# Two linear-attention layers: the q, v and k biases folded into column-centred weights that meet z + 1

## The chip, the cores and the metric

One core of one Trainium2 chip runs the whole program. TensorE (PE) multiplies matrices, VectorE (DVE), ScalarE (ACT) and GpSimd (POOL) work on tiles of 128 partitions, SyncE (SP) issues most of the transfers. Each engine runs its own list of instructions in order and waits on semaphores for the others. The metric is the device time of one execution in microseconds (us), the median of several runs.

## The reference

Two conditional linear-attention layers run over 16 sequences of 256 rows and 256 features. Layer 0 has 8 heads, layer 1 has 16; each has its own weights. Cut to what matters (layer 0; layer 1 sets masked keys to minus infinity and masked values to zero instead):

```python
xn = layernorm(x) * ln_w + ln_b
q = softmax((xn @ Wq + bq) per head, over the head's features)
k = softmax((xn @ Wk + bk + (1 - mask) * -1e6) per head, over the rows)
v = (xn @ Wv + bv) * mask
att = k^T v                      # per head
y = q att
scale, shift = split(silu(cond) @ W_emb + b_emb)
h = (layernorm(y) * ln2_w + ln2_b) * (1 + scale) + shift
x = x + silu(h) @ W_out + b_out
```

## The kernel before

The 16 sequences of the two layers make 32 items, numbered j. An item has a 256 by 256 tile of x, kept as two row tiles of 128 rows (T = 2) and, once transposed, as two column tiles (C = 2). All of x stays in SBUF, and a layer writes its result over it.

The items run through a pipeline written out by hand. A step starts item f (its statistics and z), turns and projects item tz one behind it, does q, k and v of item pr two behind, the attention of item aa three behind, and closes item o four behind. Each engine has a function `step` that lists its work in a fixed order; steps 0 to 5 and 16 to 21 are written out (static), steps 6 to 15 and 22 to 31 are loops with two steps in the body (there sequence numbers and semaphore values are registers), and `finish` drains the last four items.

The layernorm before the projections goes: DVE takes statistics of x (L790) and their mean and variance `x_mv` (L799). POOL's `x_scale` makes from them, with tiny instructions of 128x2, `x_ve` (L547, variance plus eps), `x_nm` (L548, minus the mean), `x_rstd` (L550, a power), and `x_shift` = `x_nm` * `x_rstd` (L552). ACT makes z = x * `x_rstd` + `x_shift` (L433), PE transposes z into `ps_zk` (L1103), ACT makes `z_hi`, the half-precision part (L345), DVE the rest, `z_lo` (L806). The weights are split in the same way into `w_hi` and `w_lo`, so a product takes three matmuls of 16-bit numbers: PE makes k (L1118, twelve matmuls of 256 columns for an item) and q and v together (L1135, two times six matmuls of 512 columns).

The biases enter in two places. For q and v a seventh matmul (L1139) in each group adds a row: `bias_sel` picks the two rows of `bias_hi_lo`, which hold ln_b @ W + b as a half-precision number and its rest. For k, POOL adds the column `ck` (ln_b @ Wk + bk) to the mask row `m_row` (L571, `k_add`, two instructions of 128x256 for an item), and DVE adds `k_add` to the product (`k_shift`, L816). The mask rows come by a transfer per item on SP's queue, which waits until `k_add` has used the buffer.

After x_scale, POOL adds the output's bias to x for item aa (L616, `x_plus`, 128x512), copies the columns for FiLM and the mask (`ab_col`, L592, `v_mask`, L583), and then makes `k_add`. Later in the step `y_normalise` does the small chain again for y and writes half of the normalised y (`y_z`, L603). DVE's list for a step is: z_lo, the attention's scaling (`att_e`, L860), the shift of q by its maximum (L837), the gate `g` (L917, silu's product of two tiles in SBUF), the second half's maximum and shift, `g_lo` (L923, what g's half-precision part leaves), `y_n`, the statistics of y, the residual that closes item o (L931, `x_all` from `ps_eo` and `x_plus`), `k_shift`, the statistics of x, a maximum of q, and `x_mv` for the next item.

At the start the weights of layer 0 are split (ACT L325, DVE L717) and the biases' rows computed (PE L1060 and L1075, DVE L741, ACT L332, DVE L747). Layer 1's are done in steps 3 and 4, its FiLM columns in step 18.

Of the kernel before, what the change touches and what calls it, by code (L numbers as in the profile page):

```python
# [20 lines left out]
P = 128  # L21
# [15 lines left out]
MASK1 = 1.0e30  # L37
BIG = 3.0e38
# [28 lines left out]
def two_layers(nc, x, cond_t, mask0_row, mask1_row, mask0_col, mask1_col, identity, indicators,  # L67
# [18 lines left out]
    with ctx:  # L86
# [9 lines left out]
        def sem(name):  # L96
# [18 lines left out]
        ln_b = [sb(f"ln_b{l}", [P, C * P]) for l in range(L)]  # L115
        ck = [sb(f"ck{l}", [P, C]) for l in range(L)]
        bias_hi_lo = [sb(f"bias_hi_lo{l}", [P, 2 * D], F16) for l in range(L)]
        bias_row = sb("bias_row", [64, 2 * D])
        bias_sel = sb("bias_sel", [P, P], F16)
# [17 lines left out]
        m_row, k_add = pair("m_row", [P, S]), pair("k_add", [P, C * S])  # L137
# [39 lines left out]
        neg_half_made, sel_cleared, sel_made, ind_made, block_mask_made = map(  # L177
            sem, ("neg_half_made", "sel_cleared", "sel_made", "ind_made", "block_mask_made"))
# [5 lines left out]
        k_done, k_add_ready, k_neg_ready, ek_ready = map(sem, ("k_done", "k_add_ready", "k_neg_ready", "ek_ready"))  # L184
# [57 lines left out]
        def _(sp):  # L242
# [58 lines left out]
        def _(act):  # L301
# [17 lines left out]
            def weights_high(l):  # L319

                W = 3 * D
                act.wait_ge(lnw_ready, l + 1)
                act.wait_ge(w_in_s[l], 16)
                for c in range(C):
                    nc.scalar.activation(part(w_hi[l], c, W), part(w_raw[l], c, W), ACT.Copy,  # L325
                                         scale=lnw[l][:, c:c + 1]).then_inc(w_hi_made, 1)

            def row_biases_high(l):

                act.wait_ge(rows_made, l + 1)  # L330
                act.wait_ge(sel_made, 1)
                nc.scalar.activation(bias_hi_lo[l][0:64, :], bias_row[:, :], ACT.Copy, scale=W_SCALE)\  # L332
                  .then_inc(rows_hi_made, 1)
# [116 lines left out]
            def step(s):  # L450
# [24 lines left out]
                if s.static and s.front == 0:  # L475
                    weights_high(0)
                    cond_half_tanh()
                if s.static and s.front == 1:
                    row_biases_high(0)
                if s.static and s.front == 2:  # L480
                    out_weights_high(0)
                if s.static and s.front == 3:
                    weights_high(1)
                    row_biases_high(1)
# [43 lines left out]
        def _(pool):  # L528
# [15 lines left out]
            def scale_and_shift(a, mv, ve, nm, rstd, shift, powered, done):  # L544
# [6 lines left out]
                pool.wait_ge(powered, 2 * j + 2)  # L551
                pool.tensor_tensor(shift[p][:, :], nm[p][:, :], rstd[p][:, :], ALU.mult).then_inc(done, 1)  # L552

            def x_scale(a):
# [5 lines left out]
                scale_and_shift(a, x_mv, x_ve, x_nm, x_rstd, x_shift, x_powered, x_shift_ready)  # L560

            def k_addend(a):

                j, p = a.index, a.parity
                if a.starts_layer:
                    pool.wait_ge(ck_ready, a.layer + 1)
# [54 lines left out]
            def step(s):  # L621
# [10 lines left out]
                if f.exists:  # L632
                    k_addend(f)
# [21 lines left out]
        def _(dve):  # L655
# [3 lines left out]
            def constants():  # L659
# [39 lines left out]
            def ln_bias(l):  # L699

                dve.wait_ge(col_in, 16)
                for c in range(C):
                    b = col[:, COLUMNS * l + 2 + c:COLUMNS * l + 3 + c]
                    last = vec.tensor_copy(ln_b[l][:, c * P:(c + 1) * P], b.to_broadcast([P, P]))
                last.then_inc(ln_b_ready, 1)
# [19 lines left out]

            def k_bias(l, bank):

                dve.wait_ge(ck_done, l + 1)
                vec.tensor_tensor(ck[l][:, :], bank[:, 0:C], col[:, COLUMNS * l + 4:COLUMNS * l + 6], ALU.add)\
                   .then_inc(ck_made, 1)  # L730
                dve.wait_ge(ck_made, l + 1)
                vec.tensor_scalar(ck[l][:, :], ck[l][:, :], QKV_SCALE, None, ALU.mult).then_inc(ck_ready, 1)

            def row_biases(l, bank):

                dve.wait_ge(rows_done, l + 1)
# [72 lines left out]
            def k_shift(a):  # L809
# [4 lines left out]
                wait_apart(dve, a, (k_done, j + 1), (k_add_ready, j + 1), *free)  # L814
# [556 lines left out]
```

## Time and profile before

| | |
|---|---|
| median of 3 runs | 350.72 us (350.33 to 350.96) |
| span of the profiled execution | 348.4 us |
| outside the span, median less span | 2.3 us |
| PE busy | 324.6 us (93% of the span) |
| PE weight loads busy | 250.1 us (72%) |
| DVE busy | 277.7 us (80%) |
| ACT busy | 263.6 us (76%) |
| POOL busy | 193.7 us (56%) |

The busy times are of one execution; a run's device time is its span and what lies outside it. PE's matmuls overlap, so the starts of consecutive matmuls tell their price better than their durations do. In a timeline a row gives start, duration, engine, line, operation, tile written and tiles read, and in square brackets the idle time ahead of it with what ended it. A row that ends with x2 stands for two instructions.

### The profile page before, as it was taken

What the parts mean: (1) busy time and instruction counts of PE and PEld (TensorE: products, weight loads), DVE (VectorE), ACT (ScalarE), POOL (GpSimd) and SP (SyncE); (2) the same over time, 40 slices, a digit from 0 to 9 for tenths busy, and PEclk for the clock granted to TensorE, in tenths of its full rate; (3) what the DMA queues carried; (4) which work ended last, traced back from release to release, by engine and by line L of the source; (5) the groups of instructions that cost most, each with busy time, mean ns of one, the idle gap of its engine ahead of it and who ended that gap; (6) DMA issues with size and microseconds to landing.
All of it is one profiled execution on the core that took longest, in us unless ns stands there. A gap on an engine that the chain in (4) does not pass through costs nothing.

```text
span 348.4 us, 8324 instructions
## 1 busy us (share of the span) xinstructions
PE 324.6 (93%) x2328; PEld 250.1 (72%) x2328; DVE 277.7 (80%) x903; ACT 263.6 (76%) x587; POOL 193.7 (56%) x460
## 2 busy tenths in 40 slices
PE   2689999999999999999999999999999999998844
PEld 2347777877777788778878778777788777776632
DVE  4455799888888888897889888889888888866742
ACT  4235767888777877777868888888898988877650
POOL 1252656666666666666464866666666666623160
PEclk9969999999999999999999999999999999999976
DMA  6699000000000001000000011111111111100001
GB/s 219 220 382 328 24 18 4 28 8 7 15 15 15 15 15 15 15 15 18 14 4 17 0 47 47 41 39 33 24 45 45 45 45 45 45 33 31 31 2 60
DMA packets 16567, 18.05 MB, mean 52 GB/s; under 512 B 1761, under 2 KB 14753, under 8 KB 16545
## 3 DMA queue, kind: packets, MB, share of 16 engines
q1 hardware_dynamic: 15280, 17.12, 15.3%
q10 hardware_dynamic: 1264, 0.66, 0.7%
q8 instruction: 10, 0.16, 0.2%
q14 instruction: 13, 0.10, 0.1%
HBM read 13.55 MB, written 4.23 MB: 51 GB/s over the span
## 4 chain that ended last, share of the span: by engine, by line
PE 86%; DVE 5%; DMA 3%; POOL 2%; issue 2%; ACT 1%; SPq 0%; POOLq 0%; DVEq 0%
PE ps_qv L1135 24%; PE ps_eo L1248 12%; PE ps_zk L1118 11%; PE ps_att L1193 9%; PE ps_y L1212 8%; PE ps_qy L1228 4%; PE ps_qv L1139 4%; PE ps_eo L1168 4%; PE ps_zk L1103 4%; PE ps_qy L1152 4%; DMA m1r<-in_mask_row 1%; DMA m_row<-mask_rows 1%; PE ps_y L1089 1%; PE ps_att L1089 1%; POOL x_plus L616 1%
## 5 line engine op out<-in xcount | busy, mean ns | idle before, releaser
L1135 PE MATMUL ps_qv<-w_hi,z_hi 128*128 128x512 f16 x128 | 49.3, 385 | 4.0 <-DVE bias_hi_lo L747 4.0
L547 POOL TENSOR_SCALAR y_ve<-y_mv 128x2 f32<-128x2 f32 x32 | 6.5, 202 | 81.6 <-DVE y_mv L910 81.6
L1135 PE MATMUL ps_qv<-w_lo,z_hi 128*128 128x512 f16 x128 | 49.3, 385 | 0.0
L1135 PE MATMUL ps_qv<-w_hi,z_lo 128*128 128x512 f16 x128 | 49.3, 385 | 0.0
L806 DVE SCALAR_TENSOR_TENSOR z_lo<-ps_zk,z_hi 128x512 f16<-128x512 f32 x32 | 22.0, 688 | 24.3 <-ACT z_hi L345 24.3
L616 POOL TENSOR_TENSOR x_plus<-x_all,row_b 128x512 f32<-128x512 f32 x32 | 40.7, 1271 | 0.6
L433 ACT ACTIVATE z<-x_all,x_shift,x_rstd 128x256 f32 (+1 forms) x64 | 34.5, 586 | 6.9 <-POOL x_shift L552 6.9
L1248 PE MATMUL ps_eo<-wo_hi,g_hi 128*128 128x256 f16 x128 | 36.0, 282 | 3.5 <-DVE x_all L931 1.7
L1212 PEld LDWEIGHTS ps_y<-att_e,eq_t 128*128 128x128 f32 x256 | 33.8, 190 | 6.1 <-issue 2.1
L1248 PE MATMUL ps_eo<-wo_hi,g_lo 128*128 128x256 f16 x128 | 36.1, 282 | 0.0
L1248 PE MATMUL ps_eo<-wo_lo,g_hi 128*128 128x256 f16 x128 | 36.1, 282 | 0.0
L1212 PE MATMUL ps_y<-att_e,eq_t 128*128 128x132 f32 (+1 forms) x256 | 34.7, 279 | 1.3 <-issue 1.3
L1118 PE MATMUL ps_zk<-z_hi,w_hi 128*128 128x256 f16 x128 | 35.3, 276 | 0.0
L1118 PE MATMUL ps_zk<-z_lo,w_hi 128*128 128x256 f16 x128 | 35.2, 275 | 0.0
L1118 PE MATMUL ps_zk<-z_hi,w_lo 128*128 128x256 f16 x128 | 35.2, 275 | 0.0
L571 POOL TENSOR_SCALAR k_add<-m_row,ck 128x256 f32<-128x256 f32 x64 | 30.2, 480 | 8.7 <-DMA m_row<-mask_rows 8.7
L392 ACT ACTIVATE h<-ps_qy,ab_col 128x256 f32<-128x256 f32 x64 | 32.7, 569 | 2.6 <-PE ps_qy L1228 2.6
L401 ACT ACTIVATE y_z<-y_n,y_shift,y_rstd 128x256 f32<-128x256 f32 x32 | 19.2, 599 | 20.1 <-POOL y_shift L552 20.1
L354 ACT ACTIVATE eq_t<-ps_qy 128x512 f32<-128x512 f32 x32 | 18.8, 588 | 19.7 <-PE ps_qy L1152 19.7
L372 ACT ACTIVATE ek<-k_neg,k_neg_max 128x256 f32<-128x256 f32 x64 | 31.5, 494 | 0.0
L917 DVE SCALAR_TENSOR_TENSOR g<-th,h 128x512 f32<-128x512 f32 x32 | 28.0, 874 | 3.8 <-ACT th L408 3.5
L826 DVE TENSOR_REDUCE q_max<-ps_qv 128x8 f32<-128x256 f32 (+1 forms) x64 | 26.3, 411 | 4.7 <-PE ps_qv L1135 4.7
(100 smaller groups left out, 899.5 us busy)
## 6 DMA issues: line engine op xcount, KB each, us to landing
m_row<-mask_rows SPq DMA_DIRECT2D x32, 128.0 KB, 3.1
out<-x_all SPq DMA_DIRECT2D x16, 256.0 KB, 2.2
x_all<-in_x SPq DMA_DIRECT2D x1, 2560.0 KB, 13.2
wemb<-in_w_emb SPq DMA_DIRECT2D x2, 1024.0 KB, 9.2
w_raw<-in_w_in SPq DMA_DIRECT2D x2, 768.0 KB, 6.6
x_all<-in_x SPq DMA_DIRECT2D x1, 1024.0 KB, 6.5
row_b<-in_rows SPq DMA_DIRECT2D x2, 384.0 KB, 7.1
x_all<-in_x ACTq DMA_DIRECT2D x2, 256.0 KB, 4.4
```

Source lines behind the costliest of these rows:

```text
L372: last = nc.scalar.activation(part(ek[p], c), part(k_neg[p], c), ACT.Exp, scale=-1.0, bias=k_neg_max[p][:, c:c + 1], accum_out=k_sum[p][:, ...
L392: last = nc.scalar.activation(part(h[p], c), part(ps_qy, c), ACT.Identity, scale=ab_col[p][:, 2 * c:2 * c + 1], bias=ab_col[p][:, 2 * c + ...
L433: last = nc.scalar.activation(part(z[p], t), x_all[:, bass.ds(a.sequence * N + t * D, D)], ACT.Identity, scale=x_rstd[p][:, t:t + 1], bias ...
L571: last = pool.tensor_scalar(part(k_add[p], c), m_row[p][:, :], ck[a.layer][:, c:c + 1], 1.0, ALU.add, ALU.mult)
L616: pool.tensor_tensor(x_plus[p][:, :].rearrange("p (t f) -> p t f", t=T), x_all[:, bass.ds(a.sequence * N, N)].rearrange("p (t f) -> p t f" ...
L826: vec.tensor_reduce(q_max[p][:, t * 16:t * 16 + HEADS[l]], q, AX_X, ALU.max).then_inc(q_max_ready, 1)
L917: vec.scalar_tensor_tensor(g[p][:, :], th[p][:, :], 1.0, h[p][:, :], ALU.add, ALU.mult).then_inc(g_ready, 1)
L1118: last = mm(part(ps_zk, d), w[l][:, c * W + d * P:c * W + (d + 1) * P], part(zz[p], c), start=(n == 0), stop=(n == 3 * C - 1))
L1135: last = mm(ps_qv[t][:, :], zz[p][:, c * S + t * P:c * S + (t + 1) * P], w[l][:, c * W + D:(c + 1) * W], start=(n == 0), stop=(n == 3 * C ...
L1193: last = mm(part(ps_att, c, P), left[p][:, tile], right[p][:, tile], start=(t == 0), stop=(t == T - 1))
L1212: last = mm(part(ps_y[t], c, E), eq_t[p][:, c * S + t * P:c * S + (t + 1) * P], part(att_e[l][p], c, E), start=True, stop=True)
L1248: last = mm(part(ps_eo, t), gg[p][:, c * S + t * P:c * S + (t + 1) * P], part(w[l], c), start=(n == 0), stop=(n == 3 * C - 1))
```

## The change

Since z has mean zero over the features of a row, adding one and the same row to all rows of a weight matrix leaves z @ W as it was, while (z + 1) @ W gains the column sums of W. The change uses that: `x_shift` becomes `x_nm` * `x_rstd` + 1, so that ACT writes z + 1, and each layer's weights are replaced, in place in `w_raw`, by ln_w * W + row, the row being such that the column sums are the bias. PE makes the rows (`k_row_products`, `qv_row_products`) from `fold` (ln_b - ln_w, spread over 128 columns) and `w_raw`, and for k from `kb` (bk, spread) and the identity; DVE adds the row to the scaled weights (`full_weights`), ACT takes the half-precision part (`weights_high`), DVE the rest (`low_weights`). The matmuls of L1139, the tiles `bias_hi_lo`, `bias_sel`, `ck` and `k_add` and POOL's L571 are gone, `k_shift` reads `m_row` itself, and SP's next mask row waits for `k_neg` of the item that had the buffer.

```diff
                     if not m.first_two:
-                        sp.wait_ge(k_add_ready, j - 1)
+                        sp.wait_ge(k_neg_ready, j - 1)
...
-            def scale_and_shift(a, mv, ve, nm, rstd, shift, powered, done):
+            def scale_and_shift(a, mv, ve, nm, rstd, shift, powered, done, plus=0.0):
...
                 pool.tensor_tensor(rstd[p][:, :], ve[p][:, :], neg_half[:, :], ALU.pow).then_inc(powered, 1)
-                pool.wait_ge(powered, 2 * j + 2)
-                pool.tensor_tensor(shift[p][:, :], nm[p][:, :], rstd[p][:, :], ALU.mult).then_inc(done, 1)
+                if plus:
+                    wait_apart(pool, a, (powered, 2 * j + 2))
+                    for t in range(T):
+                        last = pool.tensor_scalar(shift[p][:, t:t + 1], nm[p][:, t:t + 1], rstd[p][:, t:t + 1], plus,
+                                                  ALU.mult, ALU.add)
+                else:
+                    pool.wait_ge(powered, 2 * j + 2)
+                    last = pool.tensor_tensor(shift[p][:, :], nm[p][:, :], rstd[p][:, :], ALU.mult)
+                last.then_inc(done, 1)
...
-            def k_addend(a):
...
-                free = [] if a.first_two else [(k_neg_ready, j - 1)]
-                wait_apart(pool, a, (m_row_in[p], 8 * (j - p) + 16), *free)
-                for c in range(C):
-                    last = pool.tensor_scalar(part(k_add[p], c), m_row[p][:, :], ck[a.layer][:, c:c + 1], 1.0,
-                                              ALU.add, ALU.mult)
-                last.then_inc(k_add_ready, 1)
...
+            def full_weights(l, first, n, row, full):
 
                 W = 3 * D
                 for c in range(C):
+                    w = w_raw[l][:, c * W + first:c * W + first + n]
+                    vec.scalar_tensor_tensor(w, w, lnw[l][:, c:c + 1], row, ALU.mult, ALU.add).then_inc(full, 1)
+
+            def low_weights(l, first, n, high, ready):
+
+                W = 3 * D
+                for c in range(C):
+                    dve.wait_ge(high, C * l + c + 1)
+                    w = slice(c * W + first, c * W + first + n)
+                    last = vec.tensor_tensor(w_lo[l][:, w], w_raw[l][:, w], w_hi[l][:, w], ALU.subtract)
+                last.then_inc(ready, 1)
...
+                vec.scalar_tensor_tensor(qv_row[:, :], row_b[l][:, 0:2 * D], W_SCALE / D, bank[:, :], ALU.mult, ALU.add)\
+                   .then_inc(qv_row_made, 1)
+                dve.wait_ge(qv_row_made, l + 1)
+                full_weights(l, D, 2 * D, qv_row[:, :], wqv_full)
...
                 if s.static and s.front == 3:
                     out_weights(0)
-                    row_biases(1, ps_att)
+                    qv_weights(1, ps_att)
                 if s.static and s.front == 4:
-                    row_biases_low(1)
-                    k_bias(1, ps_att)
-                    layer_weights(1)
+                    k_weights(1, ps_att)
                 if s.static and s.front == 5:
 
                     dve.wait_ge(x_in[3], 16)
+                    qv_weights_low(1)
+                    k_weights_low(1)
...
+                for c in range(C):
+                    mm(bank[:, 0:D], part(fold[l], c, P), w_raw[l][:, c * W:c * W + D], start=(c == 0), stop=False)
                 for d in range(C):
...
+                    last = mm(bank[:, d * P:(d + 1) * P], part(kb[l], d, P), ident[:, :], start=False, stop=(d == C - 1))
+                last.then_inc(k_rows_done, 1)
...
                     for zz, w in ((z_hi, w_hi), (z_hi, w_lo), (z_lo, w_hi)):
                         last = mm(ps_qv[t][:, :], zz[p][:, c * S + t * P:c * S + (t + 1) * P],
                                   w[l][:, c * W + D:(c + 1) * W], start=(n == 0), stop=(n == 3 * C - 1))
-                        if n == 0:
-
-                            mm(ps_qv[t][:, :], bias_sel[:, :], bias_hi_lo[l][:, :], start=False, stop=False)
                         n += 1
```

POOL, in the loop of layer 0, from the power that makes `x_rstd` on; the rows without a tile are the register work and waits of the loop. Before:

```order
L550 TENSOR_TENSOR x_rstd<-x_ve,neg_half 128x2 [waits x_powered]
L551 REGISTER_ALU
L552 TENSOR_TENSOR x_shift<-x_nm,x_rstd 128x2 [waits x_powered]
L616 ISA [waits x_new,x_stats_ready]
L616 TENSOR_TENSOR x_plus<-x_all,row_b 128x512
L592 ISA [waits h_ready]
L592 COPY ab_col<-item_col 128x4
L581 REGISTER_ALU
L583 ISA [waits v_ready]
L583 COPY v_mask<-item_col 128x2
L571 TENSOR_SCALAR k_add<-m_row,ck 128x256 [waits k_neg_ready,m_row_in1]
```

After:

```order
L547 TENSOR_TENSOR x_rstd<-x_ve,neg_half 128x2 [waits x_powered]
L207 REGISTER_ALU
L551 TENSOR_SCALAR x_shift<-x_nm,x_rstd 128x1 [waits x_powered]
L551 TENSOR_SCALAR x_shift<-x_nm,x_rstd 128x1
L607 ISA [waits x_new,x_stats_ready]
L607 TENSOR_TENSOR x_plus<-x_all,row_b 128x512
L583 ISA [waits h_ready]
L583 COPY ab_col<-item_col 128x4
L572 REGISTER_ALU
L574 ISA [waits v_ready]
L574 COPY v_mask<-item_col 128x2
```

The one instruction that wrote `x_shift` has become two of half its width, the register work ahead of it now carries a wait of its own (`wait_apart`), and nothing stands behind `v_mask`, where `k_add` stood.

DVE, in static step 1, between the last of the mask's columns (`item_col`) and the first `k_shift` (L816 before, L807 after, written as ISA). Before:

```order
L694 TENSOR_SCALAR item_col0<-m0c 128x16
L695 TENSOR_SCALAR item_col1<-m1c 128x16
L741 TENSOR_TENSOR bias_row<-ps_att,row_b0 64x512 [waits rows_in0,rows_done]
L747 SCALAR_TENSOR_TENSOR bias_hi_lo0<-bias_row,bias_hi_lo0 32x512 [waits rows_hi_made]
L816 ISA k_neg0,k_neg_max0<-ps_zk,k_add0 128x256 [waits k_add_ready,k_done]
```

After:

```order
L677 TENSOR_SCALAR item_col1<-m1c 128x16
L728 SCALAR_TENSOR_TENSOR qv_row<-row_b0,ps_att 128x512 [waits rows_in0,qv_rows_done]
L702 SCALAR_TENSOR_TENSOR w_raw0<-w_raw0,lnw0,qv_row 128x512 [waits qv_row_made]
L702 SCALAR_TENSOR_TENSOR w_raw0<-w_raw0,lnw0,qv_row 128x512
L710 TENSOR_TENSOR w_lo0<-w_raw0,w_hi0 128x512 [waits wqv_high] x2
L807 ISA k_neg0,k_neg_max0<-ps_zk,m_row0 128x256 [waits m_row_in0,k_done]
```

Where two instructions made the two rows of `bias_hi_lo`, there are now five: the row of q and v, two halves of the full weights, and two of `w_lo`, the last two waiting for ACT's half-precision weights; layer 0's `w_lo` for k is made earlier, in step 0.

## Rows read from the trace of the kernel before

**Rows 1.** The page, the chain that ended last, by engine.

```profile
PE 86%; DVE 5%; DMA 3%; POOL 2%; issue 2%; ACT 1%; SPq 0%; POOLq 0%; DVEq 0%
```

**Rows 2.** Windows: length, busy us of PE, PEld, DVE, ACT, POOL; clock, DMA.

```profile
70.11:154.85 84.74, 84.74 (x632) 66.32 (x630) 73.94 (x244) 68.48 (x154) 54.08 (x127) 1.00 0.05 14
206.95:301.27 94.32, 94.32 (x702) 73.87 (x700) 82.28 (x260) 84.01 (x191) 59.98 (x140) 1.00 0.14 42
```

**Rows 3.** Timeline of POOL, one item of layer 0's loop: start, us, what.

```profile
99.50 0.55 POOL L603 TENSOR_SCALAR y_z<-y_n,y_rstd,y_shift 128x256 f32<-128x256 f32 x1 [0.19 <-POOL y_shift L552]
100.31 0.19 POOL L547 TENSOR_SCALAR x_ve<-x_mv 128x2 f32<-128x2 f32 x1 [0.26 <-DVE x_mv L799]
100.56 0.19 POOL L548 TENSOR_SCALAR x_nm<-x_mv 128x2 f32<-128x2 f32 x1
100.83 0.69 POOL L550 TENSOR_TENSOR x_rstd<-x_ve,neg_half 128x2 f32<-128x2 f32 x1
101.60 0.19 POOL L552 TENSOR_TENSOR x_shift<-x_nm,x_rstd 128x2 f32<-128x2 f32 x1
101.85 1.27 POOL L616 TENSOR_TENSOR x_plus<-x_all,row_b 128x512 f32<-128x512 f32 x1
...
103.83 0.93 POOL L571 TENSOR_SCALAR k_add<-m_row,ck 128x256 f32<-128x256 f32 x2
```

**Rows 4.** Timeline of DVE, the same item.

```profile
99.92 0.24 DVE L799 BATCH_NORM_AGGREGATE x_mv<-x_stats 128x2 f32<-128x6 f32 x2
...
102.87 0.81 DVE L917 SCALAR_TENSOR_TENSOR g<-th,h 128x512 f32<-128x512 f32 x1
...
104.57 0.73 DVE L923 SCALAR_TENSOR_TENSOR g_lo<-g,g_hi 128x512 f16<-128x512 f32 x1
...
109.38 0.24 DVE L799 BATCH_NORM_AGGREGATE x_mv<-x_stats 128x2 f32<-128x6 f32 x2
```

**Rows 5.** Timeline, one item of layer 1's loop, POOL's row and DVE's.

```profile
255.13 1.28 POOL L616 TENSOR_TENSOR x_plus<-x_all,row_b 128x512 f32<-128x512 f32 x1
...
255.93 1.02 DVE L917 SCALAR_TENSOR_TENSOR g<-th,h 128x512 f32<-128x512 f32 x1
...
257.94 0.64 DVE L923 SCALAR_TENSOR_TENSOR g_lo<-g,g_hi 128x512 f16<-128x512 f32 x1
```

**Rows 6.** Timeline of PE, one product of layer 0's loop.

```profile
101.93 0.38 PE L1139 MATMUL ps_qv<-bias_hi_lo,bias_sel 128*128 128x512 f16 x1
102.14 0.38 PE L1135 MATMUL ps_qv<-w_lo,z_hi 128*128 128x512 f16 x1
```

**Rows 7.** Timeline of PE and DVE at the start.

```profile
8.86 3.62 PE L1060 MATMUL ps_att<-w_raw,ln_b 128*128 128x512 f32 x4
...
18.64 0.61 PE L1135 MATMUL ps_qv<-w_hi,z_hi 128*128 128x512 f16 x1 [4.03 <-DVE bias_hi_lo L747]
19.04 0.63 PE L1139 MATMUL ps_qv<-bias_hi_lo,bias_sel 128*128 128x512 f16 x1
...
10.35 1.94 DVE L717 SCALAR_TENSOR_TENSOR w_lo<-w_raw,lnw,w_hi 128x768 f16<-128x768 f32 x2
```

**Rows 8.** Windows: 18.60 to 24.20, the granted clock third from the end.

```profile
18.60:24.20 5.60, 5.56 (x16) 2.56 (x17) 3.03 (x12) 1.50 (x6) 2.81 (x15) 0.50 1.03 384
```

**Rows 9.** Timeline of PE in the last 48 us, behind a pause.

```profile
316.73 0.28 PE L1248 MATMUL ps_eo<-wo_hi,g_hi 128*128 128x256 f16 x1 [1.42 <-DVE g_lo L923]
316.85 0.27 PE L1248 MATMUL ps_eo<-wo_lo,g_hi 128*128 128x256 f16 x1
```

**Rows 10.** Timeline of POOL and DVE at the start, layer 0.

```profile
23.82 0.20 POOL L552 TENSOR_TENSOR x_shift<-x_nm,x_rstd 128x2 f32<-128x2 f32 x1
23.96 0.18 POOL L583 COPY v_mask<-item_col 128x2 f32<-128x2 f32 x1
...
44.73 0.68 DVE L917 SCALAR_TENSOR_TENSOR g<-th,h 128x512 f32<-128x512 f32 x1
```

**Rows 11.** Waits of 156.65 to 197.0: total us, times, longest.

```profile
DVE x_all L931 <- PE ps_eo L1248: 2.7, 3, 1.6
```

More of the change, by code:

```diff
@@ L37 @@
 MASK1 = 1.0e30
+Z_PLUS = 1.0
 BIG = 3.0e38
@@ L114, in two_layers @@
         wo_lo = [sb(f"wo_lo{l}", [P, C * D], F16) for l in range(L)]
[L115 to L119, printed above, removed]
+        fold = [sb(f"fold{l}", [P, C * P]) for l in range(L)]
+        kb = [sb(f"kb{l}", [P, C * P]) for l in range(L)]
+        qv_row = sb("qv_row", [P, 2 * D])
         cond = sb("cond", [P, EC * B])
@@ L317, in cond_half_tanh, with weights_high, k_weights_high, qv_weights_high @@
                 nc.scalar.activation(cond_tanh_half[:, :], cond[:, :], ACT.Tanh, scale=0.5).then_inc(cond_tanh, 1)
-            def weights_high(l):
+            def weights_high(l, first, n, full, high):
                 W = 3 * D
-                act.wait_ge(lnw_ready, l + 1)
-                act.wait_ge(w_in_s[l], 16)
                 for c in range(C):
[L325 to L333, printed above, removed]
+                    act.wait_ge(full, C * l + c + 1)
+                    nc.scalar.activation(w_hi[l][:, c * W + first:c * W + first + n],
+                                         w_raw[l][:, c * W + first:c * W + first + n], ACT.Copy).then_inc(high, 1)
+            def k_weights_high(l):
+                weights_high(l, 0, D, wk_full, wk_high)
+            def qv_weights_high(l):
+                weights_high(l, D, 2 * D, wqv_full, wqv_high)
             def out_weights_high(l):
@@ L559, in x_scale @@
                 wait_apart(pool, a, (x_stats_ready, j + 1), *free)
-                scale_and_shift(a, x_mv, x_ve, x_nm, x_rstd, x_shift, x_powered, x_shift_ready)
-            def k_addend(a):
-                j, p = a.index, a.parity
-                if a.starts_layer:
-                    pool.wait_ge(ck_ready, a.layer + 1)
-                free = [] if a.first_two else [(k_neg_ready, j - 1)]
-                wait_apart(pool, a, (m_row_in[p], 8 * (j - p) + 16), *free)
-                for c in range(C):
-                    last = pool.tensor_scalar(part(k_add[p], c), m_row[p][:, :], ck[a.layer][:, c:c + 1], 1.0,
-                                              ALU.add, ALU.mult)
-                last.then_inc(k_add_ready, 1)
+                scale_and_shift(a, x_mv, x_ve, x_nm, x_rstd, x_shift, x_powered, x_shift_ready, Z_PLUS)
             def v_columns(a):
@@ L813, in k_shift @@
                 free = [] if a.first_two else [(ek_ready, j - 1)]
-                wait_apart(dve, a, (k_done, j + 1), (k_add_ready, j + 1), *free)
+                wait_apart(dve, a, (k_done, j + 1), (m_row_in[p], 8 * (j - p) + 16), *free)
                 for c in range(C):
-                    last = vec.tensor_tensor_reduce(out=part(k_neg[p], c), in0=part(ps_zk, c), in1=part(k_add[p], c),
+                    last = vec.tensor_tensor_reduce(out=part(k_neg[p], c), in0=part(ps_zk, c), in1=m_row[p][:, :],
                                                     scale=-1.0 / QKV_SCALE, scalar=BIG, op0=ALU.add, op1=ALU.min,
@@ L951, in step @@
                     block_masks()
-                    k_bias(0, ps_y[0])
-                if s.static and s.front == 1:
-                    layer_weights(0)
+                    k_weights(0, ps_y[0])
+                    k_weights_low(0)
                 if aa.exists:
@@ L1059, in row_bias_products, with k_row_products @@
                 for c in range(C):
-                    last = mm(bank[:, :], ln_b[l][:, c * P:(c + 1) * P], w_raw[l][:, c * W + D:(c + 1) * W],
+                    last = mm(bank[:, :], part(fold[l], c, P), w_raw[l][:, c * W + D:(c + 1) * W],
                               start=(c == 0), stop=(c == C - 1))
-                last.then_inc(rows_done, 1)
-            def k_bias_products(l, bank):
+                last.then_inc(qv_rows_done, 1)
+            def k_row_products(l, bank):
                 if l:
@@ L1070, in k_bias_products @@
                     pe.wait_ge(w_in_s[l], 16)
[L1072 removed]
+                    pe.wait_ge(fold_ready, L)
+                    pe.wait_ge(const_in, 32)
+                for c in range(C):
+                    mm(bank[:, 0:D], part(fold[l], c, P), w_raw[l][:, c * W:c * W + D], start=(c == 0), stop=False)
                 for d in range(C):
[L1074 to L1077 removed]
+                    last = mm(bank[:, d * P:(d + 1) * P], part(kb[l], d, P), ident[:, :], start=False, stop=(d == C - 1))
+                last.then_inc(k_rows_done, 1)
             def film_products(l, bank, first, parts):
```

111 lines of the change are left out of this document (44 added, 67 removed).

## The prediction

> **What bounds it now.** I first read the chain that ended last, which gives PE 86% [rows 1], and then PE's share of the two loops, which is all of them: 84.74 of 84.74 us and 94.32 of 94.32, at a granted clock of 1.00 [rows 2]. Both say PE. But matmuls overlap, so a busy PE can also be one that is fed just in time; in the same rows its weight loads fill 66.32 of 84.74 us (78%), while DVE fills 73.94 (87%). So I looked for a closed loop whose pieces add up to the period, on the other engines.
>
> There is one, through POOL and DVE. Take one item of layer 0. `x_mv` ends at 99.92 + 0.24 = 100.16 [rows 4]. POOL answers at 100.31, goes through `x_ve`, `x_nm`, `x_rstd` and `x_shift`, and starts `x_plus` at 101.85 [rows 3]: 1.69 us. `x_plus` takes 1.27 and ends at 103.12. The gate `g` on DVE starts at 102.87 and ends at 103.68, 0.56 behind `x_plus` [rows 4]. In layer 1 the gate starts 0.80 behind the start of `x_plus` instead of 1.02, takes 1.02 instead of 0.81, and again ends 0.54 behind the end of `x_plus` (256.41 to 256.95) [rows 5]; at the start, with no `x_plus` beside it, it takes 0.68 [rows 10]. So the gate, which reads two tiles in SBUF, stands still until POOL's `x_plus` is through. From the gate's end DVE works 5.94 us to the next end of `x_mv`, at 109.62 [rows 4]. 1.69 + 1.27 + 0.56 + 5.94 = 9.46, which is the period from 100.16 to 109.62 without a remainder. Whatever delays `x_plus` by a nanosecond lengthens each item by one; what PE sheds in the loops buys nothing there.
>
> `k_add` holds `g_lo` in the same way: `k_add` ends at 103.83 + 0.93 = 104.76 [rows 3], `g_lo` at 105.30, and it takes 0.73 in layer 0 but 0.64 in layer 1, where it comes a little later [rows 4, 5].
>
> **The change part by part.** The profiled execution has 348.4 us of span and 2.3 outside it, 350.7 together, so its rows stand for the median of 350.72.
>
> *The small chain on POOL.* Between `x_rstd` and `x_plus` stands one more tiny instruction, and a wait of its own. The wait: from the end of an instruction to the next that depends on it the idle time is 0.08 where the wait rides on the instruction (100.83 + 0.69 = 101.52 to 101.60) and 0.19 where it stands apart, as ahead of `y_z` [rows 3]. That is +0.11 in the loops, nothing in the static steps. The instruction: nothing in the trace multiplies 128x1 with a column and adds. The nearest rows are `x_ve` to `x_nm`, two of its kind, 0.25 apart [rows 3], and `x_shift` to `v_mask`, 0.14 apart [rows 10]; as some of it can lie under the register work ahead of `x_plus` I take 0.19, a tiny instruction's duration. Together 0.30 for each item. The low end is 0.14 (the wait free, the instruction at 0.14); the high end 0.52 (0.11, 0.25, and 0.08 more for each of the two, as `y_z` with two columns takes 0.55 and one `k_add` with one column 0.93 / 2 = 0.47 [rows 3]).
>
> *`k_add` gone.* `g_lo` falls from 0.73 to layer 1's 0.64, -0.09 an item in layer 0; in layer 1 nothing. The rest of the 0.93 on POOL hides under POOL's wait for y.
>
> *Loops.* Steps 6 to 15 are ten items at 0.30 - 0.09: +2.1. Steps 22 to 31 are taken as nine periods at 0.30: +2.7. Two static periods ahead of them, without the wait, 0.19: +0.4. Sum +5.2, with ends 10 x 0.05 + 11 x 0.14 = +2.0 and 10 x 0.43 + 11 x 0.52 = +10.0.
>
> *The bias matmuls.* Each costs 0.21 to 0.22 (101.93 to 102.14) [rows 6]. They count only where PE is late. From 156.65 to 197.0 it is: DVE waits three times for `ps_eo`, 2.7 us in all [rows 11], behind the FiLM products of layer 1. Some three to four of the eight bias matmuls there stand ahead of the last such wait: -0.7 (0 to -1.7). In `finish`, where PE drains four items, I take four of eight: -0.9 (0 to -1.7).
>
> *The start.* Before, PE stands still for 4.03 us ahead of its first q and v product at 18.64, until the bias rows are split [rows 7]. After, the same product waits for the full weights. The transfer of `w_raw` sets the start of the first rows as before; by 3.62 us for four passes of 512 columns [rows 7], 0.9 each, their four passes of 256 and four of 128 come to 2.7, and z's turning and the q and v rows (3.62 again) end near 14.2. DVE then makes the row and two halves, some 0.65 each (1.94 / 2 for 768 columns [rows 7], two thirds of it), ACT one more half, DVE the last rest: 14.2 + 4 x 0.65 + 0.65 + handovers = 17.7. That is -0.9. Behind the pause the first product's matmuls start 0.40 apart [rows 7], twice the 0.21 of the loop, and the granted clock is 0.50 up to 24.2 [rows 8]: that is the lower level, 1.2 GHz. The new pause is shorter, 1 to 2 us (PE now has the k products, twelve matmuls, ahead of it). Behind a pause of 1.42 us near the end PE came back at 0.12 a matmul of 256 columns, its full pace [rows 9]. So I take it that the clock stays at 2.4 GHz: ten wide matmuls and four turnings at half price, less what they then wait for `k_neg`, and two bias matmuls gone at 0.40, some -3.0, and three more bias matmuls up to step 4, -0.6. Against it: layer 1's weights pass DVE twice, full and rest, where a pass of all columns took 1.94 [rows 7] and the two bias rows went with it; I estimate 1 us more and count 1.3 with the locks and handovers. Sum -3.2, with ends -4.5 (that work hidden) and, if the clock falls all the same, -1.0.
>
> *Transfers.* SP's next mask row now waits for `k_neg` of an item instead of its `k_add`, so layer 1's weights and the later x, which stand behind it on the queue, are issued later at the start. The work of steps 1 and 2 covers that, and in the loops a row is asked for a whole period ahead. I cost it at nothing; without that cover PE would stand in step 3 for as long as `w_raw` of layer 1 is late, and the start's gain would go first.
>
> **Sum.** +5.2 - 0.7 - 0.9 - 3.2 = +0.4: 350.7 + 0.4 = **351.1 us**. A loss in the loops is about paid by a gain at the start.
>
> **The rivals.** *PE is the bound after all.* Then all 64 bias matmuls count at 0.215, -13.8, and it ends at 337. For it: rows 1 and 2. Against it: the loop closes without a remainder through POOL and DVE. The Trainium skill's page "Perfetto Trace Analysis", section "Identifying the Most-Contended Engine", holds matmul busy time to be no good measure and asks for the busy share of weight loads; by that DVE's 87% stands above PE's 78% and nothing comes of the matmuls, which this case's trace agrees with. Chance 0.04.
>
> *The gate gets in first.* If `x_plus` starts more than 0.80 later in layer 1 (1.02 in layer 0), the gate is through before it and falls to 0.68, and `x_plus` waits instead. The small chain would have to grow by well over my 0.52; the gate then saves 0.13 and 0.34 an item on today's ends: 350.7 - 1.3 - 3.1, and -4.8 outside the loops, 341.5. The Trainium skill's page "SBUF — State Buffer", section "Who interferes with whom", has the pair of ports that DVE and GpSimd share as an exclusive lock, held by whoever starts first; the rows of `g` and `x_plus` agree. Chance 0.03.
>
> *The tiny instruction hides.* With 0.14 an item the loops cost +2.0 and the whole comes to 350.7 + 2.0 - 4.8 = 347.9, faster. For it: the 0.14 of rows 10 and the register work it can lie under. Against it: the 0.19 and 0.25 of rows 3. Chance 0.12.
>
> *The clock falls in the new pause.* Then the start gives back 1.0 and not 3.2: 353.3, slower by 0.7%. For it: the old pause did that. Against it: rows 9. It decides if the pause is nearer 4 us than 1.4. Chance 0.19.
>
> **How the numbers follow.** A run of this kernel tells 0.2%, 0.7 us, from no change. The forecast case has 0.62; with some 1.5 us to either side of 351.1 it is faster 0.14, the same 0.22, slower 0.26. The clock case adds 0.18 to slower and 0.01 to the same, the hidden instruction 0.11 to faster and 0.01 to the same, the other two 0.07 to faster: faster 0.32, same 0.24, slower 0.44. For the range the ends of the terms are put together as if independent: downwards 3.2 (loops), 1.0 and 0.8 (matmuls), 1.4 (start) make 3.7; upwards 4.8, 0.7, 0.9, 2.2 make 5.4. Cut to 8 in 10, that is 347.8 to 354.8; the forecast case's own range is 349.6 to 352.6.
>
> **What would show it.** The periods between ends of `x_mv`: 9.46 goes to some 9.65 in layer 0 and up by 0.3 in layer 1; `x_shift` two rows, the first with 0.19 idle ahead of it; `g` still ends 0.55 behind `x_plus`; `g_lo` 0.64 in both layers; PE with idle time for `y_z` in the loops. The first q and v product near 17.7, its matmuls 0.21 apart. I am wrong if the loops' period falls below 9.4 (then PE was the bound, or the gate got in first), if `x_plus` follows `x_rstd` with less than 0.4 or more than 0.85, or if the first q and v product comes later than 18.6.

## The result and the profile after

| | before | after |
|---|---|---|
| median | 350.57 us (350.33 to 350.96, 4 runs) | 353.88 us (353.00 to 355.06, 4 runs) |
| ratio | | 1.0098 (1.0065 to 1.0131) |
| span of the profiled execution | 348.4 us | 351.2 us |

The changed kernel is 1% slower. A second set of six runs, on another chip beside eleven of before, gave 354.01 to 350.71, ratio 1.0107 (1.0062 to 1.0152). The page of the changed kernel, busy time by engine and the chain that ended last:

```profile
PE 315.7 (90%) x2264; PEld 241.7 (69%) x2264; DVE 288.2 (82%) x908; ACT 263.0 (75%) x589; POOL 177.5 (51%) x428
...
DVE 35%; PE 31%; POOL 14%; issue 13%; ACT 4%; DMA 1%; POOLq 1%; DVEq 0%; ACTq 0%
```

Against [rows 1] PE's share of the chain has fallen from 86% to 31%, and DVE and POOL have taken 49%. PE is still busy for 90% of the span, though 64 matmuls are gone.

Where the 2.8 us of span come from is read from the ends of `x_mv`, stretch by stretch (item numbers from 0; each number is a difference of two ends in the two traces):

| stretch | before | after | change | predicted |
|---|---|---|---|---|
| start, to item 6 | 62.42 | 60.99 | -1.43 | -3.2 |
| layer 0's loop, items 6 to 16 | 94.22 | 96.85 | +2.63 | +2.1 |
| FiLM stretch, 16 to 20 | 40.36 | 39.54 | -0.81 | -0.7 |
| static, 20 to 22 | 18.54 | 18.89 | +0.35 | +0.4 |
| layer 1's loop, 22 to 31 | 85.13 | 87.89 | +2.76 | +2.7 |
| drain, from item 31 | 47.73 | 47.03 | -0.69 | -0.9 |

The table is of one execution of each kernel. A second trace of the changed kernel (e10 below) gives 61.23 in the first row and 47.75 in the last, and the other four within 0.05. The drain's -0.69 is therefore no firm gain: in e10 the granted clock is 0.50 from 339.5 us to PE's last matmul, in the table's trace it was back at 1.00 from 343.4 to 346.6.

One item of layer 0's loop on POOL, to hold against [rows 3]:

```profile
99.89 0.19 POOL L544 TENSOR_SCALAR x_ve<-x_mv 128x2 f32<-128x2 f32 x1 [0.24 <-DVE x_mv L790]
...
100.42 0.69 POOL L547 TENSOR_TENSOR x_rstd<-x_ve,neg_half 128x2 f32<-128x2 f32 x1
101.29 0.51 POOL L551 TENSOR_SCALAR x_shift<-x_nm,x_rstd 128x1 f32<-128x1 f32 x2 [0.18 <-POOL x_rstd L547]
101.75 1.27 POOL L607 TENSOR_TENSOR x_plus<-x_all,row_b 128x512 f32<-128x512 f32 x1
```

and on DVE, against [rows 4]:

```profile
99.50 0.24 DVE L790 BATCH_NORM_AGGREGATE x_mv<-x_stats 128x2 f32<-128x6 f32 x2
...
102.51 1.07 DVE L908 SCALAR_TENSOR_TENSOR g<-th,h 128x512 f32<-128x512 f32 x1
...
104.47 0.64 DVE L914 SCALAR_TENSOR_TENSOR g_lo<-g,g_hi 128x512 f16<-128x512 f32 x1
...
109.19 0.24 DVE L790 BATCH_NORM_AGGREGATE x_mv<-x_stats 128x2 f32<-128x6 f32 x2
```

`x_shift` is now two instructions, 0.18 idle ahead of the first where there was 0.08. `x_rstd` ends at 101.11 (100.42 + 0.69) and `x_plus` starts 0.64 later, not 0.33 as in [rows 3] (before, this gap is 0.25 and 0.33 in turn, after it is 0.64 in every item). The gate has grown from 0.81 to 1.07 and still ends 0.56 behind `x_plus` (103.02 to 103.58). The period from `x_mv` to `x_mv` is 9.69. `g_lo` has fallen from 0.73 to 0.64, as without `k_add`.

The waits of the same loop, 70 to 148 us (total us, times, longest):

```profile
...
PEld ps_qy L1215 <- POOL y_z L594: 2.9, 8, 0.4
...
PE ps_eo L1235 <- DVE g_lo L914: 2.2, 8, 0.3
...
POOL x_shift L551 <- POOL x_rstd L547: 1.4, 8, 0.2
```

PE, which had no such rows, now waits for `y_z` and for `g_lo` in every item: the time that the bias matmuls gave back has turned into waiting.

### The profile page after: what moved, and what is told of

It is laid out like the page before. It is cut to its first block, busy times and chain, and to the rows that moved or that the text cites. A ratio compares the mean times of both kernels' runs of the same rounds, so it can differ in the third digit from the quotient of the medians.

```text
span 351.2 us, 8165 instructions
## 1 busy us (share of the span) xinstructions
PE 315.7 (90%) x2264; PEld 241.7 (69%) x2264; DVE 288.2 (82%) x908; ACT 263.0 (75%) x589; POOL 177.5 (51%) x428
## 4 chain that ended last, share of the span: by engine, by line
DVE 35%; PE 31%; POOL 14%; issue 13%; ACT 4%; DMA 1%; POOLq 1%; DVEq 0%; ACTq 0%
PE ps_att L1180 8%; POOL y_rstd L547 5%; PE ps_qv L1125 5%; DVE q_sub L828 5%; PE ps_qy L1215 5%; DVE y_stats L893 5%; DVE y_n L884 5%; DVE g L908 5%; DVE g_lo L914 5%; POOL y_z L594 4%; PE ps_eo L1235 4%; DVE q_max L817 3%; PE ps_zk L1109 2%; DVE y_rsum L872 2%; DVE y_mv L901 2%
## 5 line engine op out<-in xcount | busy, mean ns | idle before, releaser
L908 DVE SCALAR_TENSOR_TENSOR g<-th,h 128x512 f32<-128x512 f32 x32 | 37.9, 1183 | 3.9 <-ACT th L405 3.7
L412 ACT ACTIVATE g_hi<-g 128x512 f16<-128x512 f32 x32 | 20.1, 630 | 13.8 <-DVE g L908 13.6
L444 ACT ACTIVATE v<-ps_qv,v_mask 128x256 f32<-128x256 f32 x64 | 29.3, 457 | 1.1 <-DVE q_sub L828 1.1
```

Source lines behind the costliest of these rows:

```text
L444: nc.scalar.activation(part(v[p], t), ps_qv[t][:, D:2 * D], ACT.Copy, scale=v_mask[p][:, t:t + 1])\
L908: vec.scalar_tensor_tensor(g[p][:, :], th[p][:, :], 1.0, h[p][:, :], ALU.add, ALU.mult).then_inc(g_ready, 1)
```

## The experiments

**e1: the two-instruction `x_shift` alone.** The kernel before gets the changed kernel's small chain, with 0 added.

```diff
-                pool.wait_ge(powered, 2 * j + 2)
-                pool.tensor_tensor(shift[p][:, :], nm[p][:, :], rstd[p][:, :], ALU.mult).then_inc(done, 1)
...
+                    wait_apart(pool, a, (powered, 2 * j + 2))
+                    for t in range(T):
+                        last = pool.tensor_scalar(shift[p][:, t:t + 1], nm[p][:, t:t + 1], rstd[p][:, t:t + 1], plus,
+                                                  ALU.mult, ALU.add)
...
```

> The kernel before, with x_shift made by two instructions of 128x1 and a wait of their own as in the changed kernel, but with 0 added instead of 1; nothing else is changed, so the bias matmuls and k_add stay. Loop theory (x_plus sets the gate, the gate sets the next x_mv): x_plus follows the end of x_rstd after 0.64 us instead of 0.25 or 0.33, so every item of the loops is 0.35 longer, 10 x 0.35 + 9 x 0.35 = 6.7, and about 1 in the static steps: 358 us, periods 9.76 in layer 0 and 9.79 in layer 1. Rival (PE sets the pace, and the changed kernel lost its time elsewhere): x_plus has slack, under 1 us more, below 351.7.

Measured: 357.46 us (5 runs), ratio 1.0211 (1.0182 to 1.0239). DVE in an item of layer 0's loop:

```profile
102.30 0.24 DVE L806 BATCH_NORM_AGGREGATE x_mv<-x_stats 128x2 f32<-128x6 f32 x2
...
105.17 1.20 DVE L924 SCALAR_TENSOR_TENSOR g<-th,h 128x512 f32<-128x512 f32 x1
...
107.27 0.73 DVE L930 SCALAR_TENSOR_TENSOR g_lo<-g,g_hi 128x512 f16<-128x512 f32 x1
...
112.07 0.24 DVE L806 BATCH_NORM_AGGREGATE x_mv<-x_stats 128x2 f32<-128x6 f32 x2
```

The period is 9.77, and `g_lo` keeps its 0.73. Two instructions of 0.27 us where there was one of 0.19, and a wait of their own, cost 6.7 us on an engine that is busy for 57% of the span. The loop theory stands.

**e2: the bias matmuls alone.** They are taken from the kernel before, the q and v biases left out of the result.

```diff
-                        if n == 0:
-                            mm(ps_qv[t][:, :], bias_sel[:, :], bias_hi_lo[l][:, :], start=False, stop=False)
```

> The kernel before without the 64 bias matmuls, so the q and v biases are left out of the result; the bias rows are still made and waited for. Loop theory: the periods stay at 9.41 and 9.44; two matmuls at the low clock at the start (-0.8), three more up to step 4 (-0.6), the FiLM stretch (-0.7) and the drain (-0.7) come off: about 347.8. Rival (PE sets the pace): 64 x 0.215 = 13.8 off, 337, periods near 9.0.

Measured: 346.48 us (6 runs), ratio 0.9892 (0.9858 to 0.9926). DVE in an item of layer 0's loop:

```profile
97.76 0.24 DVE L799 BATCH_NORM_AGGREGATE x_mv<-x_stats 128x2 f32<-128x6 f32 x2
...
100.63 0.89 DVE L917 SCALAR_TENSOR_TENSOR g<-th,h 128x512 f32<-128x512 f32 x1
...
107.22 0.24 DVE L799 BATCH_NORM_AGGREGATE x_mv<-x_stats 128x2 f32<-128x6 f32 x2
```

The period is 9.46 here and 9.38 in the next item, as before. What 64 matmuls gave is 2.1 us up to item 6, 0.9 in the FiLM stretch, 0.3 in the static steps and 2.0 in the drain by the traces, and 0.2 or less in the 19 items of the loops. (The traced execution is the fastest of the six, 344.80, so this adds up to 5.5 where the medians differ by 4.3.) The start and the drain gave more than the 1.4 and 0.7 that I had expected of them.

**e3: the fold without the 1.** The changed kernel with `x_shift` in one instruction again, so the biases are left out.

```diff
-                scale_and_shift(a, x_mv, x_ve, x_nm, x_rstd, x_shift, x_powered, x_shift_ready, Z_PLUS)
+                scale_and_shift(a, x_mv, x_ve, x_nm, x_rstd, x_shift, x_powered, x_shift_ready)
```

> The changed kernel with x_shift made by one instruction as before and no 1 added, so z meets the folded weights without the 1 and the biases are left out of the result. Loop theory: x_plus follows x_rstd after 0.25 or 0.33 again, periods of 9.41 less g_lo's 0.09 = 9.32 in layer 0 and 9.42 in layer 1: 353.9 - 10 x 0.36 - 9 x 0.34 - 1 = 346. Rival (the folded weights, the mask row's wait or the missing PE work cost the time): it stays near 353, under 1.5 us gained.

Measured: 344.54 us (6 runs), ratio 0.9833 (0.9802 to 0.9864). The periods are 9.33 in layer 0, before's less `g_lo`'s 0.09, and 9.43 in layer 1, nearly before's. So all else in the change, the missing bias matmuls (4.3 by e2), the missing `k_add`, the folded weights and the mask row's wait, is worth about 6 us to the good, and the 1 added to z costs over 9.

**e4: `x_plus` first.** The changed kernel, with POOL's list in another order:

```diff
+                if aa.exists:
+                    add_out_bias(aa)
                 if f.exists:
                     x_scale(f)
                 if aa.exists:
-                    add_out_bias(aa)
                     ab_columns(aa)
```

> The changed kernel with x_plus of the same item put ahead of x_scale on POOL, so the small chain no longer stands ahead of it. Loop theory: x_plus ends over 1 us before the gate comes, the gate takes 0.68 instead of 1.07 to 1.46, and the loop through y (y_mv, y_z, the turning of y, the attention, the gate) or DVE's own work sets the period: about 9.2 in layer 0 and 9.1 in layer 1, 353.9 - 10 x 0.48 - 9 x 0.66 = 343. z comes 1.3 later but has 2.4 in hand. Rival (the lock is not what sets the period): the gate gets shorter, a wait appears behind it, and the time stays within 1 us of 353.9.

Measured: 340.60 us (6 runs), ratio 0.9691 (0.9654 to 0.9729). POOL, from one item's `y_z` on:

```profile
97.01 0.55 POOL L594 TENSOR_SCALAR y_z<-y_n,y_rstd,y_shift 128x256 f32<-128x256 f32 x1 [0.19 <-POOL y_shift L555]
97.53 1.27 POOL L607 TENSOR_TENSOR x_plus<-x_all,row_b 128x512 f32<-128x512 f32 x1
98.88 0.19 POOL L544 TENSOR_SCALAR x_ve<-x_mv 128x2 f32<-128x2 f32 x1
```

and DVE:

```profile
97.50 0.24 DVE L791 BATCH_NORM_AGGREGATE x_mv<-x_stats 128x2 f32<-128x6 f32 x2
...
100.43 0.68 DVE L909 SCALAR_TENSOR_TENSOR g<-th,h 128x512 f32<-128x512 f32 x1
...
106.72 0.24 DVE L791 BATCH_NORM_AGGREGATE x_mv<-x_stats 128x2 f32<-128x6 f32 x2
```

`x_plus` runs from 97.53 to 98.80 and is long through when the gate comes at 100.43; the gate takes 0.68. The small chain now starts 1.14 behind the end of `x_mv` (97.74 to 98.88), and in the loop nothing waits for that. The periods are 9.22 and 9.10 in turn in layer 0 and 9.11 in layer 1.

**e5: `x_plus` first in the kernel before.** The same edit, with bias matmuls and `k_add` in place.

> The kernel before with x_plus put ahead of x_scale on POOL, the bias matmuls and k_add kept. Loop theory: the gate is free of its lock, and now PE, whose work for an item is 9.3 us, is the next bound: periods of 9.3 in both loops instead of 9.41 and 9.44, so 350.7 - 10 x 0.1 - 9 x 0.13 = 348.5, with no more gained since PE still carries the bias matmuls. Rival (the y loop or DVE bounds it as in the changed kernel with x_plus first): 9.1 in both, 344.5.

Measured: 351.57 us (12 runs), ratio 1.0032 (1.0011 to 1.0054): neither. DVE in an item of layer 0's loop:

```profile
110.27 0.24 DVE L800 BATCH_NORM_AGGREGATE x_mv<-x_stats 128x2 f32<-128x6 f32 x2
...
113.12 0.68 DVE L918 SCALAR_TENSOR_TENSOR g<-th,h 128x512 f32<-128x512 f32 x1
...
119.68 0.24 DVE L800 BATCH_NORM_AGGREGATE x_mv<-x_stats 128x2 f32<-128x6 f32 x2
```

The gate is free, at 0.68, and the period is 9.41 all the same. (The 0.9 that the kernel lost lies at the start: item 6's `x_mv` ends at 63.36, against 62.42 before.) PE in that item, and the ACT instruction that its last row waits for:

```profile
109.63 0.60 PE L1169 MATMUL ps_eo<-ident,ek 128*128 128x128 f32 x4
110.06 0.60 PE L1104 MATMUL ps_zk<-ident,z 128*128 128x128 f32 x4
110.50 0.60 PE L1229 MATMUL ps_qy<-ident,y_z 128*128 128x128 f32 x4
111.10 1.13 PE L1194 MATMUL ps_att<-v,ek_row 128*128 128x128 f32 x8
```

```profile
110.26 0.60 ACT L361 ACTIVATE ek_row<-ps_eo 128x512 f32<-128x512 f32 x1
```

PE goes from one group to the next without a pause up to the turning of y at 110.50 (`y_z` was ready 0.2 earlier), and then starts the attention 0.16 later than its own pace allows, 0.24 behind the end of ACT's `ek_row`, which had waited for PE's own turning of ek at 109.63. (That last wait is inferred: `ek_row` starts 0.03 behind the turning's modelled end, 110.23, and 0.07 behind ACT's instruction before it.) This ring through PE is as long as the one through the gate, to a hundredth. I had costed PE's work at 9.3 and was wrong by that wait.

**e6: `x_plus` between `x_rstd` and `x_shift`.** The changed kernel, the two small instructions put behind `x_plus`.

```diff
                 if plus:
+                    if aa.exists:
+                        add_out_bias(aa)
                     wait_apart(pool, a, (powered, 2 * j + 2))
...
```

> The changed kernel with x_plus put between x_rstd and the two instructions of x_shift; the small chain ahead of x_plus is shorter than in either kernel, but not gone. Loop theory: x_plus starts 1.45 to 1.5 behind the end of x_mv instead of 2.01, so the loop through the gate is 9.69 - 0.55 = 9.15 in layer 0 and 9.77 - 0.55 = 9.22 in layer 1, the gate still held: 353.9 - 10 x 0.53 - 9 x 0.54 - 2 = 342. Rival (the two small instructions cost elsewhere, through z): z comes 1.3 later, and the period stays above 9.5.

Measured: 342.76 us (6 runs), ratio 0.9784 (0.9752 to 0.9815), periods 9.12 and 9.24 in turn in layer 0, 9.13 in layer 1. `x_plus` starts 1.33 behind the end of `x_mv`, earlier than the 1.45 that I had expected, and the gate is hardly held any more (0.68 in layer 0, 0.75 and 0.82 in layer 1). z later by 1.3 costs nothing.

**e7 and e8: the pause at the start filled.** Thirty matmuls of 256 columns, overwritten, ahead of the first q and v product, in the changed kernel (e7) and in e4 (e8).

```diff
+                if a.static and a.index == 0 and t == 0:
+                    for _ in range(30):
+                        mm(ps_qv[0][:, 0:D], z_hi[0][:, 0:P], w_hi[0][:, 0:D], start=True, stop=True)
                 if a.starts_layer and t == 0:
                     pe.wait_ge(wqv_ready, l + 1)
```

> The changed kernel with 30 matmuls of 256 columns more (3.3 us, their result is overwritten) in PE's pause ahead of the first q and v product. Theory (the pause of 3.4 us lowers the granted clock for the stretch 19.8 to 22.4 and with it six wide matmuls and four turnings): the clock stays at 2.4 GHz, six matmuls at 0.21 instead of 0.43, and x_mv of item 3 comes 1.5 earlier; of that 1 reaches the end: 352.7. Rival (the clock falls by itself at that time, or something other than PE sets the start): no change, or 0.3 more by a late q and v product.

> The changed kernel with both: x_plus ahead of x_scale and the 30 matmuls in the pause. If the two savings are independent, 340.6 - 1 = 339.6; if the start's saving is lost in a later wait, 340.6.

Measured: e7 353.31 us (6 runs), ratio 1.0083 (1.0054 to 1.0111), not to be told from the changed kernel; e8 338.25 us (6 runs), ratio 0.9648 (0.9622 to 0.9673), which overlaps e4's. Windows of e7 (the third number from the end is the granted clock):

```profile
18.00:22.00 4.00, 3.83 (x22) 2.05 (x22) 3.44 (x14) 1.58 (x5) 1.43 (x5) 1.00 0.72 209
22.00:25.90 3.90, 3.90 (x38) 3.82 (x36) 1.34 (x7) 2.85 (x6) 0.28 (x2) 1.00 0.83 311
25.90:29.00 3.10, 3.10 (x13) 2.14 (x13) 2.12 (x12) 0.60 (x1) 0.00 (x0) 0.50 0.74 235
```

The clock stays at 2.4 GHz through the q and v products and falls at 25.9, in the FiLM products, for some 3 us: later, but not avoided. Item 3's `x_mv` ends at 30.49, against 30.22 and 30.49 in the two traces of the changed kernel (the second is e10's). In e3, without the fill, PE's pause was 2.55 us and the fall came at 25.7 too.

**e9: neither bound.** The kernel before with `x_plus` first (e4's edit) and without the bias matmuls (e2's edit), the q and v biases left out.

> The kernel before with x_plus ahead of x_scale and without the 64 bias matmuls, so the q and v biases are left out of the result; k_add stays. Each of the two edits alone left the periods of the loops at 9.41 and 9.44. Theory of two bounds of equal length (the gate held by x_plus, and PE's own work): with both gone the periods fall to what the changed kernel with x_plus first has, 9.1 to 9.2, and the time to 346.5 - 10 x 0.2 - 9 x 0.33 = 341.5. Rival (something in the folded weights or the missing k_add made that kernel fast, not the two edits): the periods stay at 9.4, 346.5.

Measured: 343.85 us (6 runs), ratio 0.9814 (0.9775 to 0.9852). DVE in an item of layer 0's loop:

```profile
99.78 0.24 DVE L800 BATCH_NORM_AGGREGATE x_mv<-x_stats 128x2 f32<-128x6 f32 x2
...
102.64 0.68 DVE L918 SCALAR_TENSOR_TENSOR g<-th,h 128x512 f32<-128x512 f32 x1
...
109.02 0.23 DVE L800 BATCH_NORM_AGGREGATE x_mv<-x_stats 128x2 f32<-128x6 f32 x2
```

Behind the first item of each loop the periods are 9.23 to 9.30 in layer 0 and 9.13 to 9.23 in layer 1. Either edit alone leaves 9.41; both bring it down. The total is 2.3 above what I expected. By the traces the loops are 3.7 shorter than in e2, where I had expected 5.0, and the start lost 2.5: item 6's `x_mv` ends at 62.84, against 60.33 in e2. Why the start lost is open.

**e10: the changed kernel once more.**

> The changed kernel once more, for a narrower interval beside the kernel before on one chip: 1.010 of it, 353 to 355, by every theory; its first four runs lay in two pairs, 353.0 and 354.9, and this shows whether that is spread or two levels.

Measured: 354.01 us (352.44 to 355.94, 6 runs), ratio 1.0107. The six are spread evenly, so the two pairs of the first four were spread and not two levels.

## Why the prediction was right, and where it was off

The forecast was 351.1 us, 0.4 above before; the kernel took 353.88, 3.2 above the 350.72 that the forecast stood on. That lies in the stated range, near its upper end, but outside the forecast case's own 349.6 to 352.6. It is nearest to the rival "The clock falls in the new pause", 353.3, to which I gave 0.19. So the range held because it made room for that rival, not because the sum was right: of the 2.4 us of span by which the sum was off, 1.8 lie at the start and 0.5 in layer 0's loop. (A slip in the range's sum, the start's lower end as 1.4 where -4.5 from -3.2 leaves 1.3, moves nothing.)

**The loop through the gate.** Right, and shown: adding only the small instructions and their wait lengthens the items (e1), taking only them away shortens them (e3), and moving `x_plus` out of the loop frees the gate (e4, e6).

**"What PE sheds in the loops buys nothing there".** Right for this change (e2). But the reason I gave, that the ring through POOL and DVE closes without a remainder and so PE has slack, was only half of it. A ring that closes shows that it is a bound, not that it is the only one; PE's ring closes at 9.41 too (e5), and only with both open do the items get shorter (e9). The rival that PE is the bound was put too low in that sense. The change shortened the one ring and lengthened the other, and the longer one sets the time.

**The term for the small chain, 0.30 an item.** The mechanism was right, the size a little low: 0.64 less 0.25 or 0.33 is 0.35 on average. The wait was sized right (0.10 more, 0.11 predicted); the two instructions take 0.27 each, with 0.24 from the first start to the second, where I took 0.19 for one more. `g_lo` gave its 0.09. Layer 0's loop came to +2.63 for +2.1, layer 1's to +2.76 for +2.7.

**The matmuls outside the loops.** The FiLM stretch (-0.81 for -0.7) and the static items (+0.35 for +0.4) came within 0.2. The drain's -0.69 for -0.9 is luck. Two traces of the changed kernel differ there by 0.7 (47.03 and, in e10, 47.75, no gain at all). Without the matmuls alone (e2) the drain was 2.0 shorter, twice the term, with some 4 us at the lower clock instead of 10; without the longer small chain (e3) it was 46.0. So the term was too small and the chain's part in the drain was left out, but how much each is worth there these traces don't tell. The transfers were taken at nothing, and that held: between 20 and 62 us the changed kernel's waits list none for a transfer.

**The start: -1.43 for -3.2.** The step that failed is "So I take it that the clock stays at 2.4 GHz". PE around its first q and v product in the changed kernel:

```profile
14.09 0.27 PE L1109 MATMUL ps_zk<-z_hi,w_lo 128*128 128x256 f16 x1
17.73 0.39 PE L1125 MATMUL ps_qv<-w_hi,z_hi 128*128 128x512 f16 x1 [3.37 <-DVE w_lo L710]
17.95 0.38 PE L1125 MATMUL ps_qv<-w_lo,z_hi 128*128 128x512 f16 x1
...
19.84 0.63 PE L1125 MATMUL ps_qv<-w_hi,z_hi 128*128 128x512 f16 x1
20.27 0.63 PE L1125 MATMUL ps_qv<-w_lo,z_hi 128*128 128x512 f16 x1
```

The product starts at 17.73, where I had put it. But the k products ahead of it went at 0.11 each and ended at 14.36, so the pause is 3.4 us and not 1 to 2. And the granted clock, in windows (third number from the end):

```profile
14.40:17.70 3.30, 0.00 (x0) 0.00 (x0) 2.16 (x5) 2.13 (x4) 1.87 (x10) 1.00 0.95 337
17.70:19.00 1.30, 1.27 (x6) 0.65 (x7) 1.30 (x7) 0.00 (x0) 0.00 (x0) 1.00 0.75 290
19.00:22.40 3.40, 3.40 (x11) 1.66 (x10) 1.76 (x6) 2.20 (x7) 1.71 (x6) 0.51 0.57 173
22.40:26.00 3.60, 3.60 (x34) 3.48 (x33) 1.70 (x7) 2.34 (x5) 0.00 (x0) 0.99 0.58 231
```

It holds through the pause and the first product, and falls to the lower level at 19.1, until 22.5: six wide matmuls at 0.43 instead of 0.22 and four turnings at 0.81 together instead of 0.44, 1.7 us on PE. Item 3's `x_mv` ends 2.38 earlier than before (32.60 to 30.22), where the terms up to there, -0.9 and -3.0, make -3.9: nearly all of the miss is there. From item 3 to item 6 the start then lost 0.95, for +0.7 predicted (the matmuls and layer 1's weights).

The rival had its condition right, the pause being nearer 4 us than 1.4, though the clock fell behind the first product and not in the pause. In nine traces PE's pause there is 3.3 to 4.5 us and the fall comes at 16.4 to 19.3 us; in the three others it is 2.55 us (e3) or filled (e7, e8), and the fall comes at 25.7 to 26.0. So the length of the pause goes with where the clock falls, but none of the twelve traces is without a fall, and why it comes with PE busy is open.

At item 5 the start was still 4.69 ahead (49.74 against 54.43), at item 6 it was 1.43. That is mainly work that moved. DVE before:

```profile
51.36 1.94 DVE L717 SCALAR_TENSOR_TENSOR w_lo<-w_raw,lnw,w_hi 128x768 f16<-128x768 f32 x2
...
54.20 0.23 DVE L799 BATCH_NORM_AGGREGATE x_mv<-x_stats 128x2 f32<-128x6 f32 x2
...
55.78 0.67 DVE L917 SCALAR_TENSOR_TENSOR g<-th,h 128x512 f32<-128x512 f32 x1
```

and after:

```profile
49.50 0.24 DVE L790 BATCH_NORM_AGGREGATE x_mv<-x_stats 128x2 f32<-128x6 f32 x2
...
52.33 1.11 DVE L908 SCALAR_TENSOR_TENSOR g<-th,h 128x512 f32<-128x512 f32 x1
...
57.89 1.96 DVE L710 TENSOR_TENSOR w_lo<-w_raw,w_hi 128x512 f16<-128x512 f32 x4
```

Layer 1's `w_lo` stood ahead of item 5's `x_mv` and now stands ahead of item 6's. The period from item 4 to 5 fell from 12.38 to 9.43, the one from 5 to 6 rose from 7.99 to 11.24, and the two together rose from 20.37 to 20.67. POOL's `x_plus` in that step, before and after:

```profile
56.47 1.26 POOL L616 TENSOR_TENSOR x_plus<-x_all,row_b 128x512 f32<-128x512 f32 x1
```

```profile
51.62 1.27 POOL L607 TENSOR_TENSOR x_plus<-x_all,row_b 128x512 f32<-128x512 f32 x1
```

Before, the gate came 0.69 ahead of `x_plus` and was free, at 0.67; after, `x_plus` was first and held it, to 1.11. I had let the order of the two stand, and that cost 0.4 at most: in e4, with `x_plus` out of the way, the gate is free in that step and starts as far behind `x_mv` as in the changed kernel (2.57, 2.59),

```profile
50.52 0.24 DVE L791 BATCH_NORM_AGGREGATE x_mv<-x_stats 128x2 f32<-128x6 f32 x2
...
53.33 0.68 DVE L909 SCALAR_TENSOR_TENSOR g<-th,h 128x512 f32<-128x512 f32 x1
```

and the period from item 5 to 6 is still 10.93.

## What to carry to other kernels

Look for the rings of waits that close on the period, and expect more than one: a tuned pipeline can have two of equal length, and then an edit that shortens one gives nothing until the other is opened. Count tiny instructions on a half-idle engine by the ring they stand in, not by the engine's share: here 0.35 us of them and their wait in each of 19 items cost 6.7 us (e1), more than the 4.3 that leaving out 64 matmuls gave (e2). And before adding work ahead of an instruction that locks another engine out, ask whether that instruction must stand behind it at all: moving one line (e4) turned a loss of 1.0% into a gain of 3.1%.

## What the hardware showed that I had not expected

- A POOL instruction of 128x1 with a column for its factor takes 0.27 us, longer than the same kind of instruction on 128x2 without one (0.19), and the next starts 0.24 behind it.
- The lock between the gate and POOL works in both directions. Where the gate was first, POOL's tiny `x_shift` stood still: 0.70 instead of 0.19 beside the gate of 55.78 in the kernel before, and in e4 the two 0.95 instead of 0.51, beside the gate of 100.43.
- The granted clock at the start: 0.50 from 17.3 to 24.2 in the kernel before, from 19.1 to 22.5 in the changed one, from 25.9 to 29.3 with the pause filled (e7). It fell with PE standing still, just behind PE's first product, and with PE busy, but for 0.2 us, for 12 us on end.
